# A two-layer graph network: 30 groups of 31 sorted and 22 plain tiles in place of 34 groups of 31 and 16

## The chip, the cores and the metric

The kernel runs on one core of a Trainium2 chip. Its time is the device time of one execution in microseconds (us); less is better. In what follows PE is TensorE (PEld its weight loads), DVE is VectorE, ACT is ScalarE, POOL is GpSimd and SP is SyncE, which here only issues DMAs.

## What is computed

There are 6250 nodes with 64 features and 206250 directed edges, sorted by their destination `dst`; every node has itself among its sources, so a node has 33 edges on average. Two layers follow each other, each on the normalised and rectified state `h = max(layernorm(x), 0)`, and each added to `x`:

```python
# layer 0, edge features of 16 columns
msg = relu(h[src] + (edge_attr_16 @ W_edge.T + b_edge))
agg = segment_sum(msg, dst)
z   = (h + agg) @ W1.T + b1
z   = relu(gamma * (z - mean(z)) * rsqrt(var(z) + 1e-5) + beta)   # over the nodes
x   = x + z @ W2.T + b2
# layer 1, edge features of 64 columns
Y   = relu(concat(h[src], edge_attr_64) @ M_W.T + M_b)
Z   = segment_sum(Y, dst)
x   = x + relu(concat(h, Z) @ U_W.T + U_b)
```

In both layers an edge's message is therefore relu(a row of a node table + a projected edge row), and the messages of a node are summed.

## The kernel before

The edges are cut into tiles of 128, padded to 1645 tiles. A group is 47 consecutive tiles (`BATCH`): 31 sorted tiles (`BUCKET`) and 16 plain ones (`PLAIN`). There are 34 such groups (`NB`), and a last part that holds only plain tiles (14 with edges in them), so 35 plain parts (`PARTS`). The two kinds of tiles get their node rows in different ways.

*Sorted tiles.* The 3968 edges of a group are put into 50 columns by `src % 50`, each with 128 slots. DVE ranks the edges of each column (`match_columns`, `rank_in_row`, `sum_columns`, `slots`), TensorE projects the edge features for both layers at once (`project`, L1205, 128 columns per tile), ACT copies the result into `stage` (`evacuate`, L909 and L912), and POOL writes each tile of `stage` into `edge_store` in DRAM by an indirect DMA of 128 rows (`scatter`, L768): 31 of them in a group. This is done in layer 0 only; layer 1 reads the same store. SP fills the store's group with zeros ahead of that (`fill`) and loads it back, sorted, behind it (`load_edges`). In a sorted group, a node row is then a product of TensorE: a 0/1 matrix that says which of the 125 nodes of a column each slot wants (`match_src` on DVE; kept for layer 1 in `src_store`) times the node table in three bf16 parts (`gather`, L1255 and L1256). The group is three turns ahead of its use (`AHEAD`).

*Plain tiles.* POOL fetches the node rows from the table in DRAM by an indirect DMA per tile (`gather_plain`, L798), 16 in a group in each of the two layers, into one of two row buffers. In layer 0 their edge features are projected by `project_plain` (L1205), copied by ACT to `plain_e` (`evacuate_plain`, L921), and layer 1's half is stored and loaded later.

*Units.* Work goes on in units of 8 columns (7 units for a sorted group: six of 8, one of 2) or 8 plain tiles (2 units). A turn of `dense_turn` has the seven units of the next sorted group and then the two units of the current plain part, nine steps (`NK`). In each step DVE adds the rows to the edge part and writes `pre` (two adds for a sorted unit, L1688 and L1691, one for a plain unit, L1707), then writes a 0/1 matrix of destinations `dst_match` (`match_dst`, L1676; 128 columns wide for sorted units, 72 for plain ones: `WINDOW` and `PLAIN_WINDOW`). ACT rectifies `pre` into `msg` (`relu`, L979), TensorE multiplies `msg` by `dst_match` and so sums the messages of a window of nodes (`scatter`, L1272), two steps behind DVE. `pre`, `msg` and `dst_match` have two slots each. A finished window is copied by ACT (`copy_window`), multiplied by a weight (`weight`, L1287) and added by DVE into the sums (`accumulate`, L1670).

*Order.* Each engine's order is written out by hand, and semaphores order the engines among themselves. POOL's order in layer 0 is: scatters of groups 0 to 2, and then for each turn `gather_plain(m)` and the scatters of group m + 3; in layer 1 only the gathers. Between them stand waits that hold POOL back: for row buffers (`plain_used`), for staged chunks (`evacuated_n`), and pacing waits on a step of the turn (`PAIR_STEPS`, one for each pair of gathers in layer 0; `CHUNK_STEPS`, one for each chunk of four scatters; `PAIR_UNITS`, in layer 1). SP's order in a turn (`turn`) is: store the source matrix, wait until a group's scatters have landed and load it (`next_edges`), attribute loads for the quarters of the group three ahead (`load`), fill, attribute load of the first plain unit, wait for the gathers of the turn and load the next indices (`next_plain_idx`), attribute load of the second plain unit, and so on.

A fallback (`general`) computes everything over all nodes; it is entered when a column of a group has over 128 edges or a window is too narrow for its nodes.

```python
def relu(layer, step, slot, nt):
    d = dense_sems[layer]
    act.wait_ge(d.scattered, step + 1)
    act.activation(msg[:, slot, 0:nt, :], pre[:, slot, 0:nt, :], ACT.Relu).then_inc(d.relu_done, 1)
```

`relu_done` starts at 2, so DVE's `wait_ge(d.relu_done, step + 1)` ahead of a step's add asks for the ReLU of two steps before.

Of the kernel before, what the change touches and what calls it, by code (L numbers as in the profile page):

```python
# [8 lines left out]
BF16 = mybir.dt.bfloat16  # L9
# [6 lines left out]
D = 64  # L16
# [22 lines left out]
PLAIN_WINDOW = 72  # L39
# [7 lines left out]
PLAIN_CHUNKS = [(t, min(CHUNK, PLAIN - t)) for t in range(0, PLAIN, CHUNK)]  # L47
NPC = len(PLAIN_CHUNKS)
# [12 lines left out]
PLAIN_UNITS = [(t, min(UNIT, PLAIN - t)) for t in range(0, PLAIN, UNIT)]  # L61
# [12 lines left out]
PAIR_STEPS = (-4, -3, -3, -2, -2, -1, -1, 0)  # L74
CHUNK_STEPS = (1, 1, 2, 2, 3, 3, 4, 4)

PAIR_UNITS = (0, 0, 1, 2, 3, 4, 5, 6)
# [39 lines left out]
assert NK % 2 == 1 and NL % 2 == 0 and FIRST_LOADS % 2 == 0 and NPC == 2 * NV and NV == 2 and LAST_TILES > UNIT  # L117
# [115 lines left out]
def build(nc, x, idx, dst, attr0, attr1, params, out):  # L233
# [8 lines left out]
    with ExitStack() as ctx:  # L242
# [35 lines left out]
        match_cols = BUCKET * NODE_COLS // 2  # L278
        ranking = sb("ranking", [P, counted_cols + match_cols + NB * BUCKET])
        counted = ranking[:, 0:counted_cols].rearrange("p (t j) -> p t j", j=RANK_COLS)  # L280
        col_match = ranking[:, counted_cols:counted_cols + match_cols].bitcast(BF16).rearrange("p (t j) -> p t j", j=NODE_COLS)
        column = ranking[:, counted_cols + match_cols:]
# [10 lines left out]
        ln_sum = sb("ln_sum", [NODE_P, NODE_COLS])  # L293
        ln_mean = sb("ln_mean", [NODE_P, NODE_COLS])
        ln_var = sb("ln_var", [NODE_P, NODE_COLS])
        ln_std = sb("ln_std", [NODE_P, NODE_COLS])
        ln_inv = sb("ln_inv", [NODE_P, NODE_COLS])
# [11 lines left out]
        dst_parts = sb("dst_parts", [P, GENERAL, 4])  # L309
# [5 lines left out]
        arena = sb("arena", [P, 2 * e_cols + turned_cols + max(turned_cols, 2 * TILES)])  # L315
        attr_cols = 2 * QUARTER * P
# [22 lines left out]
        attr_buf = cols(side, 0, attr_cols, KD).rearrange("k (s e) -> k s e", s=2)  # L339
# [20 lines left out]
        at += 2 * UNIT * D  # L360
# [140 lines left out]
        def _(sp):  # L501
            def load_attr(m, at, nt, slot):

                for rows_at, kd, attr in ((0, EDGE_DIM[0], attr0), (EDGE_DIM[0], EDGE_DIM[1], attr1)):
                    sp.dma_start(attr_buf[rows_at:rows_at + kd, slot, 0:nt * P],
                                 attr[bass.ds(m, 1), :, at * P:(at + nt) * P].rearrange("a d e -> (a d) e"))\
                        .then_inc(attr_landed[slot], 16)
# [9 lines left out]
            def load(m, q):  # L517
# [3 lines left out]
                else:  # L521
                    sp.wait_ge(plain_projected, (m - 1) * NPC + 2 * (q % 2 + 1))
# [3 lines left out]
                else:  # L526
                    load_attr(m, plain_at(m) + PLAIN_UNITS[q - NQ][0], UNIT, q % 2)
# [230 lines left out]
        def _(pool):  # L758
# [25 lines left out]
            def gather_plain(layer, n, s, paced=False):  # L784
# [64 lines left out]
        def _(act):  # L849
# [65 lines left out]
            def evacuate_plain(m, c, bank):  # L915
# [3 lines left out]
                act.wait_ge(dense_sems[0].plain_used, plain_units(m - 1, c // 2))  # L919
# [96 lines left out]
            def dense_turn(layer, n, s, more=False, first=False, last=False, bank=None):  # L1016
# [24 lines left out]
                for v, (t, nt) in enumerate(PLAIN_UNITS):  # L1041
# [4 lines left out]
                    if layer == 0:  # L1046
                        for c in range(2 * v, 2 * v + 2):
# [4 lines left out]
            def last_plain(layer, m):  # L1052
# [109 lines left out]
        def _(pe):  # L1162
# [46 lines left out]
            def project(m, s, c, slot, loads):  # L1209
# [9 lines left out]
                project_tiles(slot, c, nt, (s + 1 + c) % 2).then_inc(projected, 1)  # L1219
# [808 lines left out]
```

## Time and profile before

| | |
|---|---|
| time, median of 3 runs (lowest, highest) | 3043.65 us (3037.01, 3045.71) |
| the profiled execution's own time | 3040.69 us |
| its span, first to last instruction | 3038.8 us |
| PE busy | 1734.6 us (57%), 19647 matmuls |
| PEld busy | 1506.2 us (50%) |
| DVE busy | 1842.9 us (61%), 2944 instructions |
| ACT busy | 743.0 us (24%), 1745 instructions |
| POOL busy | 2253.5 us (74%), 2185 instructions |
| DMA, mean over the span | 205 GB/s, 695286 packets |
| mean granted TensorE clock | 0.742 of full speed |

Busy times leave out waits, and register, branch, semaphore and DMA-issuing instructions. POOL's indirect DMAs are counted, each for the time in which POOL works on it, not until its data have landed. The span has four parts: a start to about 149 us in which the first three groups are scattered and the node table is made, layer 0 up to about 2200 us, a passage between the layers (batch norm, second table) up to about 2270 us, and layer 1 with a short end. "Issue" in a list of waits is time in which the engine waited for nothing that the profile shows.

### The profile page before, as it was taken

The page shows a single profiled execution, that of the slowest core. Times are in us where ns is not written, and L with a number is a line of the kernel's source. Part 1 is how long each engine was busy: PE and PEld are TensorE (multiplying, and loading weights), DVE is VectorE, ACT ScalarE, POOL GpSimd, SP SyncE. Part 2 cuts the span into 40 slices and gives each one's busy share as a digit, 9 for nine tenths or more (in the row PEclk, how much of TensorE's full clock was granted, in tenths as well). Part 3 has the DMA queues.
Part 4 walks back from the last instruction along what each step waited for, and adds up shares of the span by engine and source line. Part 5 has one row for each costly group of instructions (what it writes and reads, how often), then busy time and mean ns, then how long its engine had stood idle before and what let it go on. Part 6 is the DMA issues. An engine that isn't in the chain of part 4 may idle for free. (4 is left out here: it accounts for less than half of the span.)

```text
span 3038.8 us, 60974 instructions
## 1 busy us (share of the span) xinstructions
PE 1734.6 (57%) x19647; PEld 1506.2 (50%) x19647; DVE 1842.9 (61%) x2944; ACT 743.0 (24%) x1745; POOL 2253.5 (74%) x2185
## 2 busy tenths in 40 slices
PE   4465555455554555545555455553657777777773
PEld 3354454345453454534555345543546665656562
DVE  7665546445554455544555445554459998898882
ACT  2322222112222122211222112221243332222220
POOL 5777777777777777777777777777716777777774
PEclk9866767667666676766767667667769999998995
DMA  8887776787776877778777787776539898898871
GB/s 276 229 241 216 219 210 205 193 216 223 219 209 191 220 230 214 206 193 221 228 216 204 196 223 227 214 203 159 152 85 241 222 223 203 211 219 200 208 170 45
DMA packets 695286, 621.65 MB, mean 205 GB/s; under 512 B 495876, under 2 KB 605432, under 8 KB 690736
## 3 DMA queue, kind: packets, MB, share of 16 engines
q1 hardware_dynamic: 604152, 403.49, 52.3%
q0 software_dynamic: 69440, 107.94, 12.3%
q10 hardware_dynamic: 21624, 109.32, 11.2%
q8 instruction: 40, 0.66, 0.1%
q14 instruction: 30, 0.25, 0.0%
HBM read 351.93 MB, written 268.62 MB: 204 GB/s over the span
## 5 line engine op out<-in xcount | busy, mean ns | idle before, releaser
L798 POOL DMA_INDIRECT gathered_rows<-node_table_l,plain_slot x1116 | 1116.7, 1001 | 362.2 <-issue 318.8
L768 POOL DMA_INDIRECT edge_store<-side,slot_idx x1054 | 1129.0, 1071 | 342.3 <-issue 325.5
L1205 PE MATMUL ps_p<-w_both,side 80*128 80x128 f32 x3228 | 593.5, 347 | 742.9 <-DMA side<-attr 622.4
L1676 DVE TENSOR_TENSOR arena<-par,dst_rel 128x1024 f32<-128x1024 f32 (+1 forms) x476 | 524.9, 1103 | 674.9 <-PE ps_w L1272 673.4
L1205 PEld LDWEIGHTS ps_p<-w_both,side 80*128 80x128 f32 x3228 | 528.1, 251 | 771.1 <-issue 585.8
L979 ACT ACTIVATE arena<-arena 128x512 f32<-128x512 f32 (+1 forms) x616 | 366.5, 595 | 2008.9 <-DVE arena L1691 972.4
L1272 PE MATMUL ps_w<-arena 128*64 128x128 f32 (+1 forms) x5708 | 421.1, 300 | 73.4 <-ACT arena L979 52.6
L1272 PEld LDWEIGHTS ps_w<-arena 128*64 128x64 f32 x5708 | 326.8, 163 | 123.4 <-DVE arena L1676 47.0
L1688 DVE TENSOR_TENSOR arena<-ps_g,arena 128x512 f32<-128x512 f32 (+1 forms) x476 | 297.0, 624 | 84.8 <-PE ps_g L1256 78.4
L1691 DVE TENSOR_TENSOR arena<-ps_g,arena 128x512 f32<-128x512 f32 (+1 forms) x476 | 301.9, 634 | 16.4
L1272 PE MATMUL ps_p<-arena 128*64 128x128 f32 x3332 | 248.3, 296 | 92.8 <-DVE arena L1676 80.5
L1255 PE MATMUL ps_g<-tab,src_rest 125*128 125x128 bf16 x1292 | 193.0, 253 | 162.4 <-DVE src_rest L1661 162.0
L1272 PEld LDWEIGHTS ps_p<-arena 128*64 128x64 f32 x3332 | 199.4, 147 | 116.9 <-ACT arena L979 103.2
L1255 PEld LDWEIGHTS ps_g<-tab,src_rest 125*128 125x128 bf16 x1292 | 143.7, 118 | 204.7 <-DVE src_rest L1661 184.9
L909 ACT ACTIVATE side<-ps_p 128x512 f32<-128x512 f32 (+1 forms) x272 | 156.4, 576 | 109.4 <-PE ps_p L1205 107.0
L1256 PE MATMUL ps_g<-tab,src_rest 125*128 125x64 bf16 x1292 | 183.1, 222 | 0.0
L1707 DVE TENSOR_TENSOR arena<-gathered_rows,plain_e 128x512 f32<-128x512 f32 x70 | 48.6, 694 | 172.3 <-ACT plain_e L921 144.6
L1256 PEld LDWEIGHTS ps_g<-tab,src_rest 125*128 125x128 bf16 x1292 | 137.9, 112 | 2.2
L1676 DVE TENSOR_TENSOR arena<-par,plain_rel 128x576 f32<-128x576 f32 x140 | 105.2, 751 | 7.7 <-PE ps_p L1272 7.3
L1595 DVE TENSOR_REDUCE col_sum<-ranking 128x50 bf16<-128x1550 bf16 x34 | 108.0, 3178 | 0.1
L1255 PE MATMUL ps_g<-tab,ranking 125*128 125x128 bf16 x850 | 99.8, 234 | 13.2 <-DVE tab L1518 9.5
L1707 DVE TENSOR_TENSOR arena<-gathered_rows,side 128x512 f32<-128x512 f32 x70 | 48.3, 689 | 86.5 <-DMA gathered_rows<-node_table_l,plain_slot 77.8
(139 smaller groups left out, 1892.2 us busy)
## 6 DMA issues: line engine op xcount, KB each, us to landing
edge_store<-zeros SPq DMA_DIRECT2D x34, 3300.0 KB
arena<-edge_store SPq DMA_DIRECT2D x34, 1650.0 KB, 11.1
side<-attr SPq DMA_DIRECT2D x172, 256.0 KB
arena<-edge_store SPq DMA_DIRECT2D x34, 1056.0 KB
src_rest<-mark_rows ACTq DMA_DIRECT2D x34, 832.0 KB
src_store<-src_rest SPq DMA_DIRECT2D x34, 832.0 KB
arena<-edge_store SPq DMA_DIRECT2D x34, 594.0 KB
plain_store<-plain_e SPq DMA_DIRECT2D x35, 512.0 KB
```

What stands on the lines that cost most here:

```text
L768: pool.indirect_dma_start(out=store, in_=stage[:, c, i, :], in_offset=None, out_offset=bass.IndirectOffsetOnAxis(ap=slot_idx[:, s, t + i:t ...
L798: pool.indirect_dma_start(out=rows[s][:, i, :], out_offset=None, in_=table[layer], in_offset=bass.IndirectOffsetOnAxis(ap=plain_slot[:, s, ...
L909: act.activation(stage[:, c, 0:nt, :].rearrange("p t (l r) -> p t l r", l=2)[:, :, :, 0:D], ps_p[(s + 1 + c) % 2][:, 0:nt * P].rearrange(" ...
L979: act.activation(msg[:, slot, 0:nt, :], pre[:, slot, 0:nt, :], ACT.Relu).then_inc(d.relu_done, 1)
L1205: last = pe.matmul(ps_p[bank][:, i * P:(i + 1) * P], attr_buf[:, slot, e:e + P], w_both[:, :], start=True, stop=True)
L1255: pe.matmul(ps_g[:, to:to + 2 * D], match, tab[:, j + t, 0:2, :].rearrange("p k d -> p (k d)"), start=True, stop=False)
L1256: last = pe.matmul(ps_g[:, to + D:to + 2 * D], match, tab[:, j + t, 2, :], start=False, stop=True)
L1272: mm = pe.matmul(sums[t % 2 * D:(t % 2 + 1) * D, 0:width], msg[:, slot, t, :], dst_match[:, slot, t, 0:width], start=(first and t <= 1), s ...
L1595: dve.tensor_reduce(col_sum[:, :], col_match[:, :, :].rearrange("p t j -> p j t"), AX_X, ALU.add).then_inc(col_summed, 1)
L1676: dve.tensor_tensor(dst_match[:, slot, 0:nt, 0:width], iota[:, 0:width].unsqueeze(1).broadcast_to([P, nt, width]), rel.unsqueeze(2).broadc ...
L1688: dve.tensor_tensor(pre[:, slot, 0:nt, :], parts[:, :, 0, :], edge[p][:, j:j + nt, at:at + D], ALU.add)\
L1691: dve.tensor_tensor(pre[:, slot, 0:nt, :], parts[:, :, 1, :], pre[:, slot, 0:nt, :], ALU.add).then_inc(d.rows_used, 1)
```

## The change

There are 30 groups of 53 tiles, 31 sorted and 22 plain, and a last part of 22 plain tiles. The plain tiles of a part are worked on in two units of 12 and 10 tiles (three chunks of projection each) in place of two of 8, and matched over 96 columns in place of 72. The buffers follow: `attr_buf` and `dst_match` become lists of regions of fitting size, `msg` has slots of 12 tiles, and `pre` has one slot of 12 tiles in place of two of 8. With one slot, DVE's add of a step waits for the ReLU of the step before (`step + 2`). The layer norm's small tiles and the fallback's `dst_parts` lie in `window`'s space. The pacing lists have 11 entries in place of 8.

```diff
-PLAIN = 16
+PLAIN = 22
 BATCH = BUCKET + PLAIN
-TILES = 1645
+TILES = 1643
...
-PLAIN_WINDOW = 72
+PLAIN_WINDOW = 96
+PLAIN_UNIT = 12
...
+UNIT_CHUNKS = PLAIN_UNIT // CHUNK
...
-PLAIN_UNITS = [(t, min(UNIT, PLAIN - t)) for t in range(0, PLAIN, UNIT)]
+PLAIN_UNITS = [(t, min(PLAIN_UNIT, PLAIN - t)) for t in range(0, PLAIN, PLAIN_UNIT)]
...
-PAIR_STEPS = (-4, -3, -3, -2, -2, -1, -1, 0)
+PAIR_STEPS = (-4, -4, -3, -3, -2, -2, -1, -1, 0, 0, 0)
 CHUNK_STEPS = (1, 1, 2, 2, 3, 3, 4, 4)
-PAIR_UNITS = (0, 0, 1, 2, 3, 4, 5, 6)
+PAIR_UNITS = (0, 0, 1, 1, 2, 3, 3, 4, 5, 5, 6)
...
-        ln_sum = sb("ln_sum", [NODE_P, NODE_COLS])
...
+        ln_sum, ln_mean, ln_var, ln_std, ln_inv = [
+            window[:, :, :].rearrange("p s w -> p (s w)")[0:NODE_P, i * NODE_COLS:(i + 1) * NODE_COLS] for i in range(5)]
...
-        attr_buf = cols(side, 0, attr_cols, KD).rearrange("k (s e) -> k s e", s=2)
+        attr_buf = [cols(side, 0, PLAIN_UNIT * P, KD), cols(side, PLAIN_UNIT * P, attr_cols - PLAIN_UNIT * P, KD)]
...
-        dst_match = cols(arena, at, 2 * UNIT * WINDOW).rearrange("p (s t w) -> p s t w", s=2, w=WINDOW)
-        at += 2 * UNIT * WINDOW
-        pre = cols(arena, at, 2 * UNIT * D).rearrange("p (s t d) -> p s t d", s=2, d=D)
-        at += 2 * UNIT * D
-        msg = cols(arena, at, 2 * UNIT * D).rearrange("p (s t d) -> p s t d", s=2, d=D)
+        match_cols = max(UNIT * WINDOW, PLAIN_UNIT * PLAIN_WINDOW)
+        dst_match = {width: [cols(arena, at + s * match_cols, tiles * width).rearrange("p (t w) -> p t w", w=width) for s in range(2)]
+                     for tiles, width in ((UNIT, WINDOW), (PLAIN_UNIT, PLAIN_WINDOW))}
+        at += 2 * match_cols
+        pre = cols(arena, at, PLAIN_UNIT * D).rearrange("p (t d) -> p t d", d=D)
+        at += PLAIN_UNIT * D
+        msg = cols(arena, at, 2 * PLAIN_UNIT * D).rearrange("p (s t d) -> p s t d", s=2, d=D)
...
-                    load_attr(m, plain_at(m) + PLAIN_UNITS[q - NQ][0], UNIT, q % 2)
+                    load_attr(m, plain_at(m) + PLAIN_UNITS[q - NQ][0], PLAIN_UNITS[q - NQ][1], q % 2)
...
-                act.activation(msg[:, slot, 0:nt, :], pre[:, slot, 0:nt, :], ACT.Relu).then_inc(d.relu_done, 1)
+                act.activation(msg[:, slot, 0:nt, :], pre[:, 0:nt, :], ACT.Relu).then_inc(d.relu_done, 1)
...
-                        for c in range(2 * v, 2 * v + 2):
+                        for c in range(UNIT_CHUNKS * v, UNIT_CHUNKS * (v + 1)):
                             project_plain(m, c, more, (bank + c) % 2)
...
-                dve.wait_ge(d.relu_done, step + 1)
+                dve.wait_ge(d.relu_done, step + 2)
...
-                    dve.tensor_tensor(pre[:, slot, 0:nt, :], parts[:, :, 0, :], edge[p][:, j:j + nt, at:at + D], ALU.add)\
+                    dve.tensor_tensor(pre[:, 0:nt, :], parts[:, :, 0, :], edge[p][:, j:j + nt, at:at + D], ALU.add)\
                         .then_inc(d.high_added, 1)
```

## Rows read from the trace of the kernel before

**Rows 1.** The page's costliest groups, POOL's two; columns as the line says.

```profile
L798 POOL DMA_INDIRECT gathered_rows<-node_table_l,plain_slot x1116 | 1116.7, 1001 | 362.2 <-issue 318.8
L768 POOL DMA_INDIRECT edge_store<-side,slot_idx x1054 | 1129.0, 1071 | 342.3 <-issue 325.5
```

**Rows 2.** Waits of POOL: waited for, us in total, times, longest us.

```profile
POOL edge_store L768 <- issue: 325.5, 1001, 20.7
POOL gathered_rows L798 <- issue: 318.8, 1046, 0.3
POOL gathered_rows L798 <- PE ps_g L1256: 17.2, 49, 2.5
```

**Rows 3.** POOL in order of time, a turn of layer 0: start, us, what, idle before.

```profile
1549.16 0.96 POOL L768 DMA_INDIRECT edge_store<-side,slot_idx  x1 [0.30 <-issue]
1550.42 0.97 POOL L798 DMA_INDIRECT gathered_rows<-node_table_l,plain_slot  x1 [0.30 <-issue]
1567.95 0.94 POOL L798 DMA_INDIRECT gathered_rows<-node_table_l,plain_slot  x1 [0.30 <-issue]
1569.20 1.91 POOL L798 DMA_INDIRECT gathered_rows<-node_table_l,plain_slot  x1 [0.31 <-PE ps_w L1272]
1571.41 1.00 POOL L768 DMA_INDIRECT edge_store<-side,slot_idx  x1 [0.30 <-issue]
```

**Rows 4.** POOL in order of time: first and last of each layer, and two waits.

```profile
22.35 1.93 POOL L768 DMA_INDIRECT edge_store<-side,slot_idx  x1 [20.68 <-issue]
...
2197.55 0.94 POOL L798 DMA_INDIRECT gathered_rows<-node_table_l,plain_slot  x1 [0.30 <-issue]
...
2269.32 0.96 POOL L798 DMA_INDIRECT gathered_rows<-node_table_l,plain_slot  x1 [14.38 <-DMA node_table_l<-side]
...
2296.92 0.94 POOL L798 DMA_INDIRECT gathered_rows<-node_table_l,plain_slot  x1 [6.08 <-DVE tab L1518]
...
2319.89 0.94 POOL L798 DMA_INDIRECT gathered_rows<-node_table_l,plain_slot  x1 [2.55 <-PE ps_g L1256]
...
3007.43 0.94 POOL L798 DMA_INDIRECT gathered_rows<-node_table_l,plain_slot  x1 [0.30 <-issue]
```

**Rows 5.** Windows for line 798: stretch and its length, POOL busy (count), clock, DMA.

```profile
140.00:2200.00 2060.00, 555.42 (x558) 0.68 0.74 209
2250.00:3010.00 760.00, 561.29 (x558) 0.90 0.82 195
```

**Rows 6.** DVE in order of time, beside the long gather of rows 3.

```profile
1569.06 1.23 DVE L1676 TENSOR_TENSOR arena<-par,dst_rel 128x1024 f32<-128x1024 f32 x1 [22.91 <-PE ps_w L1272]
```

**Rows 7.** DVE's groups by form, 2400 to 2800 us of layer 1.

```profile
L1676 DVE TENSOR_TENSOR arena<-par,dst_rel 128x1024 f32<-128x1024 f32 x118 | 143.4, 1215 | 0.0
...
L1676 DVE TENSOR_TENSOR arena<-par,plain_rel 128x576 f32<-128x576 f32 x38 | 28.6, 752 | 3.5 <-PE ps_p L1272 3.5
L1707 DVE TENSOR_TENSOR arena<-gathered_rows,side 128x512 f32<-128x512 f32 x39 | 26.9, 689 | 33.8 <-DMA gathered_rows<-node_table_l,plain_slot 33.8
L1676 DVE TENSOR_TENSOR arena<-par,dst_rel 128x256 f32<-128x256 f32 x20 | 8.3, 415 | 0.0
```

**Rows 8.** Windows, all engines: PE, PEld, DVE, ACT, POOL busy (count), clock, DMA.

```profile
2500.00:2800.00 300.00, 214.41 (x3406) 179.68 (x3408) 264.96 (x392) 87.71 (x186) 229.69 (x231) 0.93 0.90 211
```

**Rows 9.** DVE in order of time, a step of layer 1: add and match.

```profile
2600.49 0.69 DVE L1691 TENSOR_TENSOR arena<-ps_g,arena 128x512 f32<-128x512 f32 x1
2601.10 1.21 DVE L1676 TENSOR_TENSOR arena<-par,dst_rel 128x1024 f32<-128x1024 f32 x1
```

**Rows 10.** ACT in order of time, the ReLU of that step.

```profile
2601.29 0.63 ACT L979 ACTIVATE arena<-arena 128x512 f32<-128x512 f32 x1 [1.82 <-DVE arena L1691]
```

**Rows 11.** PE in order of time, layer 0: projection, plain scatter, wait for attributes.

```profile
1578.91 2.05 PE L1205 MATMUL ps_p<-w_both,side 80*128 80x128 f32 x16
...
1593.24 1.23 PE L1272 MATMUL ps_w<-arena 128*64 128x72 f32 x16
...
1627.91 2.07 PE L1205 MATMUL ps_p<-w_both,side 80*128 80x128 f32 x8 [18.47 <-DMA side<-attr]
```

**Rows 12.** ACT in order of time, layer 0: a plain chunk's copy.

```profile
1587.70 0.60 ACT L921 ACTIVATE plain_e<-ps_p 128x512 f32<-128x512 f32 x1 [0.25 <-PE ps_p L1205]
```

More of the change, by code:

```diff
@@ L116 @@
 assert NG == NU and GROUP == UNIT
-assert NK % 2 == 1 and NL % 2 == 0 and FIRST_LOADS % 2 == 0 and NPC == 2 * NV and NV == 2 and LAST_TILES > UNIT
+assert NK % 2 == 1 and NL % 2 == 0 and FIRST_LOADS % 2 == 0 and NPC == UNIT_CHUNKS * NV and NV == 2 and LAST_TILES > PLAIN_UNIT
 PARAMS = {}
@@ L277, in build @@
         counted_cols = (BUCKET + 1) * RANK_COLS
-        match_cols = BUCKET * NODE_COLS // 2
-        ranking = sb("ranking", [P, counted_cols + match_cols + NB * BUCKET])
+        marks_cols = BUCKET * NODE_COLS // 2
+        ranking = sb("ranking", [P, counted_cols + marks_cols + NB * BUCKET])
         counted = ranking[:, 0:counted_cols].rearrange("p (t j) -> p t j", j=RANK_COLS)
-        col_match = ranking[:, counted_cols:counted_cols + match_cols].bitcast(BF16).rearrange("p (t j) -> p t j", j=NODE_COLS)
-        column = ranking[:, counted_cols + match_cols:]
+        col_match = ranking[:, counted_cols:counted_cols + marks_cols].bitcast(BF16).rearrange("p (t j) -> p t j", j=NODE_COLS)
+        column = ranking[:, counted_cols + marks_cols:]
         equal = sb("equal", [P, 480], BF16)
@@ L314, in build @@
         e_cols = NODE_COLS * HALF_ROW
-        arena = sb("arena", [P, 2 * e_cols + turned_cols + max(turned_cols, 2 * TILES)])
-        attr_cols = 2 * QUARTER * P
+        dense_cols = 2 * max(UNIT * WINDOW, PLAIN_UNIT * PLAIN_WINDOW) + 3 * PLAIN_UNIT * D + EARLY * P // 2
+        arena = sb("arena", [P, 2 * e_cols + max(dense_cols, turned_cols + max(turned_cols, 2 * TILES))])
+        attr_cols = (PLAIN_UNIT + max(QUARTER, PLAIN - PLAIN_UNIT)) * P
         stage_cols = len(CHUNKS) * CHUNK * ROW
@@ L521, in load @@
                 else:
-                    sp.wait_ge(plain_projected, (m - 1) * NPC + 2 * (q % 2 + 1))
+                    sp.wait_ge(plain_projected, (m - 1) * NPC + UNIT_CHUNKS * (q % 2 + 1))
                 sp.sem_inc(released, 1)
@@ L790, in gather_plain @@
                     pool.sem_inc(released, 1)
-                    for i in range(v * UNIT, v * UNIT + nt):
+                    for i in range(v * PLAIN_UNIT, v * PLAIN_UNIT + nt):
                         if paced and layer == 0 and i % 2 == 0:
@@ L1060, in last_plain @@
                     if layer == 0:
-                        for c in range(2 * v, 2 * v + 2):
+                        for c in range(UNIT_CHUNKS * v, UNIT_CHUNKS * (v + 1)):
                             evacuate_plain(m, c, c % 2)
@@ L1199, in prefix, with project_tiles @@
                 pe.matmul(ps_p[s][:, 0:NODE_COLS], lower_b[:, :], col_sum[:, :], start=True, stop=True).then_inc(prefixed, 1)
-            def project_tiles(slot, c, nt, bank):
+            def project_tiles(slot, at, nt, bank):
                 for i in range(nt):
-                    e = (c % 2 * CHUNK + i) * P
-                    last = pe.matmul(ps_p[bank][:, i * P:(i + 1) * P], attr_buf[:, slot, e:e + P],
+                    e = (at + i) * P
+                    last = pe.matmul(ps_p[bank][:, i * P:(i + 1) * P], attr_buf[slot][:, e:e + P],
                                      w_both[:, :], start=True, stop=True)
@@ L1218, in project @@
                         pe.wait_ge(plain_staged, plain_chunks(m - (AHEAD + 1), NPC - 1))
-                project_tiles(slot, c, nt, (s + 1 + c) % 2).then_inc(projected, 1)
+                project_tiles(slot, c % 2 * CHUNK, nt, (s + 1 + c) % 2).then_inc(projected, 1)
             def project_first(m, s, c):
@@ L1225, in project_plain @@
             def project_plain(m, c, more, bank):
-                q, nt = NQ + c // 2, PLAIN_CHUNKS[c][1]
+                q, nt = NQ + c // UNIT_CHUNKS, PLAIN_CHUNKS[c][1]
                 pe.wait_ge(attr_landed[q % 2], attr_loads(m, q) * 32)
@@ L1332, in dense_turn @@
                     if layer == 0:
-                        for c in range(2 * v, 2 * v + 2):
+                        for c in range(UNIT_CHUNKS * v, UNIT_CHUNKS * (v + 1)):
                             project_plain(m, c, more, (bank + c) % 2)
@@ L1341, in last_plain @@
                     if layer == 0:
-                        for c in range(2 * v, 2 * v + 2):
+                        for c in range(UNIT_CHUNKS * v, UNIT_CHUNKS * (v + 1)):
                             project_plain(m, c, False, c % 2)
@@ L1702, in plain_step @@
                 if layer == 0:
-                    dve.wait_ge(plain_staged, plain_chunks(m, 2 * v + 1))
+                    dve.wait_ge(plain_staged, plain_chunks(m, UNIT_CHUNKS * v + UNIT_CHUNKS - 1))
                 else:
                     dve.wait_ge(plain_l1_landed[s], n * 16 + 16)
-                dve.wait_ge(d.relu_done, step + 1)
-                dve.tensor_tensor(pre[:, slot, 0:nt, :], rows[s][:, t:t + nt, :], plain_part[layer][s][:, t:t + nt, :],
+                dve.wait_ge(d.relu_done, step + 2)
+                dve.tensor_tensor(pre[:, 0:nt, :], rows[s][:, t:t + nt, :], plain_part[layer][s][:, t:t + nt, :],
                                   ALU.add).then_inc(d.plain_used, 1)
```

22 lines of the change are left out of this document (9 added, 13 removed).

## The prediction

> **What bounds the kernel now.** I read the costliest groups first. POOL issues 2170 indirect DMAs, 1054 scatters into the bucket store and 1116 gathers of plain rows. Their own time plus the idle before them is 1129.0 + 342.3 + 1116.7 + 362.2 = 2950 us of a 3038.8 us span [rows 1]. The question is then whether POOL waits for others or only for itself. The list of waits answers it: nearly all of the idle time is put down to "issue", in 2047 pieces that are 0.3 us each except one of 20.7 at the start [rows 2]. The order of time shows the same: a gather of 0.94 us, 0.30 us of nothing, the next gather, and the 0.30 us are there also where a turn passes from scatters to gathers and back [rows 3]. So an indirect DMA occupies POOL for its duration plus 0.3 us, in layer 0 and in layer 1, and POOL is never late for another reason. From its first scatter at 22.35 to the end of the last gather of layer 0 at 2198.5 are 2176.1 us, and from 2269.32 to 3008.4 in layer 1 are 739.1; in layer 1 two short waits (6.08 and 2.55) are all it has beside that [rows 4]. Only about 124 us (22 at the start, 71 between the layers, 30 at the end) are not set by POOL. The chain of waits on the page ends early and wanders between engines; its shares mislead here, the gap-free queue does not.
>
> The terms follow from durations. A scatter: 1.071 + (342.3 - 20.7)/1053 = 1.376 us [rows 1, 4]. A gather: 555.42/558 = 0.995 in layer 0, 561.29/558 = 1.006 in layer 1 [rows 5], each with 318.8/1046 = 0.305 of issue [rows 2], so 1.300 and 1.311. Test: 1054 x 1.376 + 558 x 1.300 = 2175.7, against the 2176.1 just read.
>
> **The change part by part.** *Groups.* Scatters run once, in layer 0: 34 x 31 = 1054 become 30 x 31 = 930. Gathers run in both layers. Before, each layer gathers 34 x 16 and 14 in the last part, 558; afterwards 31 x 22 = 682, since the last part now holds 1612 - 30 x 53 = 22 tiles. Layer 0 thus issues 1612 indirect DMAs before and after; 124 scatters become 124 gathers: 124 x (1.300 - 1.376) = -9.4 us. Layer 1 only gains: 124 x 1.311 = +162.6 us.
>
> From that go the two waits of layer 1 [rows 4]. The one at 2296.92 is for the table's low part; 22 gathers instead of 16 before it take 28.8 us from 2269.3, to 2298, so it is gone. The one at 2319.89 is for a gather of TensorE that then lies some 10 us ahead of POOL. That is 8.6 - 0.6 = -8.0 us. Sum for layer 1: +154.6.
>
> *What fewer groups remove elsewhere* (four turns of ranking, matching, filling the store, loading edges, DVE's and TensorE's seven units per layer) is worth nothing on the path, because POOL goes on without a gap beside it. It would be worth a full turn each if POOL were not the cover; that is a rival below.
>
> *Plain units of 12 and 10 tiles over 96 columns.* DVE's forms of layer 1 give about 1.04 ns for each further element: 256, 576 and 1024 elements take 415, 752 and 1215 ns [rows 7]. Add and match of a turn's two units take 2 x (0.689 + 0.752) = 2.88 us now and, for adds of 768 and 640 and matches of 1152 and 960 elements, about 0.96 + 1.35 + 0.82 + 1.15 = 4.28 then: +1.4 us a turn. In layer 1 DVE is busy 264.96 of 300 us [rows 8], 18.5 of a turn of 16 x 1.311 = 21.0 us. Then it is 19.9 of 22 x 1.311 = 28.8. Covered. In layer 0 a turn goes from 63.5 to 71.3 us by POOL (22 x 1.300 + 31 x 1.376). TensorE gets 6 more projected tiles (12 matmuls at 2.05/16 to some 0.24 us, 1.5 to 2.8 us) and 6 wider scatters (1.23/16 x 96/72 each, 0.6 us), ACT two more evacuations of 0.60 [rows 11, 12], DVE 1.4: at most 6 us in a row. The second plain unit's attributes are issued by SP behind the landing of the gathers, which end 6 x 1.3 = 7.8 us later, but the turn is as much longer. TensorE stands idle 18.47 us in each such turn, waiting for an attribute load queued on SP behind POOL's scatters [rows 11]; some 12 us of that stay. Covered; were it not, POOL's scatters would wait for staged chunks, which is late next.
>
> *One input buffer for the ReLU.* DVE may start a step's add only when the ReLU of the step before is done; behind the waiting add stand the match of the same step and all that DVE does later. Now the add ends at 2601.18, the ReLU runs from 2601.29 to 2601.92, and DVE's match until 2602.31 [rows 9, 10]: the ReLU is over 0.4 us before DVE wants the buffer, and both need the same older scatter. Bounds: 0, and the whole ReLU with its start exposed in all 9 steps, 9 x (0.63 + 0.11) = 6.7 us a turn. I take 0: even 19.9 + 6.7 = 26.6 lies below the 28.8 of POOL.
>
> *Pacing lists.* They hold back POOL at earlier steps of the other engines; where they stand now, no gap is over 0.31 [rows 3]. Bounds: 0 and perhaps 0.5 us for each of 61 turns, 30 us; I take 0, as in the rows. *Layer-norm and fallback buffers* only move. The fallback over all nodes is not entered: counted from the reference's inputs, the widest sorted group spans 124 of 128 nodes and the widest plain part 90 of 96.
>
> *The two ends.* Behind a layer's last gather one unit of 10 tiles instead of 6 runs alone: add and match 1.97 instead of about 1.16 us, ReLU and scatter some 0.5 us more: +1.3 us twice, +2.6.
>
> Sum: -9.4 + 154.6 + 2.6 = +147.8 us. The profiled execution took 3040.69 us (its span is 3038.8, 1.9 lies around it), 3 us below the median of 3043.65. That gives 3188.5 by its own time and 3191.5 on the median; I write 3190.
>
> **A rule on the stretch.** Gathers have a floor of 0.94 us and are longer when they start beside certain DVE work: one that begins at 1569.20, 0.14 us into a match of 1.23 us, lasts 1.91 [rows 3, 6]. The Trainium skill, "SBUF — State Buffer", section "Who interferes with whom", says that a DVE instruction with two SBUF inputs shuts out a GpSimd instruction that reads SBUF for its whole length. By this rule the stretch follows DVE's time in such forms, not the number of gathers. Layer 1 has now 34 x (6 x 1.215 + 0.415 + 2.88) = 360 us of them [rows 7] and afterwards 30 x 7.7 + 31 x 4.28 = 364, so the 35 us of stretch would stay, an added gather would cost the floor of 1.249 us, and the sum would be 7.7 us lower, 3182. The trace agrees in that instance, but I keep the mean of the rows.
>
> **Rivals.** *A: the turn is the unit of cost (other side).* If DVE's and TensorE's turn set the pace and POOL merely ran along, fewer turns would be faster. Layer 1: 34 x 21.0 to 30 x (21.0 + 1.4), -42 us; layer 0: 34 x 63.5 to 30 x (63.5 + 6), -74; together about 2925. For it: DVE is at 88% in layer 1 and only 2.5 us of a turn are to spare. Against it: it needs gaps of over 0.3 us in POOL's queue, and there are none in either layer. It decides from the point where DVE's turn exceeds 28.8 us in layer 1 or the others' 71 us in layer 0.
>
> *B: the single buffer and the wider units lengthen a turn of layer 1 beyond POOL's.* It takes 31 us instead of 19.9: every ReLU exposed (6.7) and 4.4 more where ReLU waits for TensorE's scatter. Price 30 x (31 - 28.8) = 66 on top, 3256. For it: add, ReLU and scatter then form one chain with a queue in each. Against it: the 0.4 us of slack in a step and the 8.9 us in a turn.
>
> *C: the added gathers hide.* The change would do in layer 1 only what it does in layer 0, swap DMAs, and end near -9.4 + 2.6, 3037. It would need POOL idle in layer 1 for 160 us; the rows show 8.
>
> **Numbers.** Forecast 0.87, A 0.04, B 0.07, C 0.02. About 0.3%, 9 us, is what a measurement of this kernel can tell from no change: faster 0.05 (A and half of C), same 0.01, slower 0.94. The range: downwards the stretch shrinks with the groups (-10 in layer 0), gathers at the floor (-8), no end cost (-3), a run at the fast end (-7): 3162, I write 3160. Upwards the pacing (30) and a little of B: 3225. That leaves out A, C and most of B.
>
> **What would show it.** POOL's list must show 930 scatters near 1.07 us, 1364 gathers near 1.00, gaps of 0.30 and no wait of note; layer 0 from the first scatter to the last gather about 2167 us, layer 1 about 893. DVE's idle time in layer 1 must grow from 2.5 to some 9 us a turn, ending on gathered rows. A gap of over 1 us in POOL's queue once a turn, released by TensorE or by ACT, would speak for B; a shorter layer 1 would show the whole reading wrong.

## The result, and the profile after

The changed kernel takes 3210.63 us (median of 8 runs, 3205.51 to 3212.69) against 3040.07 us for the kernel before (8 runs, 3037.01 to 3054.38): ratio 1.0552, 95% interval 1.0536 to 1.0568. It is 171 us slower. The forecast was 3190 in 3160 to 3225. The profiled execution took 3203.89 us, just below the fastest of these, with a span of 3201.8 us; against the span before that is +163.0, and the sum of the prediction was +147.8.

POOL's two groups on the page after, in the columns of [rows 1]:

```profile
L800 POOL DMA_INDIRECT gathered_rows<-node_table_l,plain_slot x1364 | 1391.8, 1020 | 428.4 <-issue 404.7
L770 POOL DMA_INDIRECT edge_store<-side,slot_idx x930 | 989.5, 1064 | 303.9 <-issue 299.6
```

The counts are those worked out. A scatter lasts 1.064 us against 1.071 [rows 1], but a gather 1.020 against 1.001: the first sign of what the prediction missed. The waits of POOL after, columns as in [rows 2]:

```profile
POOL gathered_rows L800 <- issue: 404.7, 1328, 0.3
POOL edge_store L770 <- issue: 299.6, 916, 20.7
POOL side L837 <- DVE window L1485: 48.7, 7, 27.6
POOL gathered_rows L800 <- DMA node_table_l<-side: 13.0, 1, 13.0
POOL gathered_rows L800 <- PE ps_g L1258: 9.1, 30, 0.3
```

POOL still waits for nobody: every wait beside the start and the passage between the layers is 0.3 us. The two short waits of layer 1 [rows 4] are gone, as forecast. POOL in order of time, its first and last indirect DMA in each layer:

```profile
22.33 2.01 POOL L770 DMA_INDIRECT edge_store<-side,slot_idx  x1 [20.66 <-issue]
...
2198.38 0.94 POOL L800 DMA_INDIRECT gathered_rows<-node_table_l,plain_slot  x1 [0.30 <-issue]
...
2267.76 0.95 POOL L800 DMA_INDIRECT gathered_rows<-node_table_l,plain_slot  x1 [13.04 <-DMA node_table_l<-side]
...
3169.72 0.94 POOL L800 DMA_INDIRECT gathered_rows<-node_table_l,plain_slot  x1 [0.30 <-issue]
```

Layer 0 takes 2177.0 us from first to last, against 2176.1 [rows 4]; layer 1 takes 902.9, against 739.1. The passage and the end are 1.7 us shorter together. So +0.9 + 163.8 - 1.7 = +163.0: between these two executions all of the loss lies in layer 1. The other 7.6 us of the medians' 170.6 were not profiled; in the three other runs below that leave layer 0 of the change as it is, that layer takes 2180.4 to 2183.0 us. Line 800 in windows, columns as in [rows 5]:

```profile
140.00:2205.00 2065.00, 696.48 (x682) 0.66 0.69 193
2250.00:3180.00 930.00, 695.35 (x682) 0.81 0.64 154
```

In layer 0 a gather now lasts 1.021 us and not 0.995, in layer 1 1.020 and not 1.006 [rows 5]. The other engines got slacker, as [rows 8] against this line of the same stretch shows (PE, PEld, DVE, ACT, POOL busy, clock, DMA):

```profile
2500.00:2800.00 300.00, 174.17 (x2526) 148.75 (x2528) 204.80 (x278) 66.08 (x134) 230.97 (x227) 0.81 0.69 163
```

DVE falls from 265 to 205 us of 300, and it waits some 9 us a turn for gathered rows (its waits in that stretch: waited for, us, times, longest):

```profile
DVE arena L1709 <- DMA gathered_rows<-node_table_l,plain_slot: 96.1, 11, 9.9
```

**Where the unforecast part is.** In layer 1 the longer gathers stand beside DVE's plain units. POOL in order of time, one turn and a bit:

```profile
2706.99 0.94 POOL L800 DMA_INDIRECT gathered_rows<-node_table_l,plain_slot  x1 [0.30 <-issue]
2708.24 1.51 POOL L800 DMA_INDIRECT gathered_rows<-node_table_l,plain_slot  x1 [0.30 <-issue]
...
2725.14 1.64 POOL L800 DMA_INDIRECT gathered_rows<-node_table_l,plain_slot  x1 [0.30 <-issue]
2727.09 1.27 POOL L800 DMA_INDIRECT gathered_rows<-node_table_l,plain_slot  x1 [0.30 <-issue]
```

and DVE at the same times:

```profile
2707.78 1.15 DVE L1678 TENSOR_TENSOR arena<-par,plain_rel 128x960 f32<-128x960 f32 x1
...
2725.01 0.96 DVE L1709 TENSOR_TENSOR arena<-gathered_rows,side 128x768 f32<-128x768 f32 x1
2726.19 1.36 DVE L1678 TENSOR_TENSOR arena<-par,plain_rel 128x1152 f32<-128x1152 f32 x1 [0.22 <-PE ps_p L1274]
```

A gather that starts while such an instruction runs ends 0.81 to 0.82 us after that instruction does, in each of the three (2709.75 after 2708.93, 2726.78 after 2725.97, 2728.36 after 2727.55); one that starts outside takes 0.94. Over the whole of layer 1 the excess that stands beside plain adds and matches grew from 16 to 43 us; beside the sorted matches it fell from 19 to 8. The excess of all indirect DMAs over 0.942 us (gathers) and 0.956 us (scatters), which I call stretch, is summed, to about 1 us, from the order of time of each run in this table, beside the length of each layer by POOL:

| kernel | layer 0, us | stretch | layer 1, us | stretch |
|---|---|---|---|---|
| before | 2176.1 | 150 | 739.1 | 35 |
| changed | 2177.0 | 153 | 902.9 | 52 |
| changed, 18 of 22 gathers in layer 1 | 2183.0 | 159 | 745.0 | 45 |
| changed, 14 of 22 gathers in layer 1 | 2181.6 | 158 | 633.2 | 44 |
| changed, 16 of 22 gathers in layer 0 | 1958.6 | 152 | 903.5 | 53 |
| changed, constant row in PSUM | 2180.4 | 157 | 857.8 | 6.5 |
| before, one ReLU buffer | 2173.9 | 148 | 757.7 | 54 |
| before, 96 columns | 2191.7 | 165 | 751.4 | 47 |
| before, constant row in PSUM | 2178.7 | 151 | 710.0 | 6 |
| before, row in PSUM and one buffer | 2171.2 | 146 | 715.9 | 11 |
| before, row and prefix in PSUM | 2176.4 | 148 | 712.7 | 6.5 |

### The profile page after: what moved, and what is told of

Read it like the earlier page. It is cut to its first block, busy times and chain, and to the rows that moved or that the text cites. A ratio compares the mean times of both kernels' runs of the same rounds, so it can differ in the third digit from the quotient of the medians.

```text
span 3201.8 us, 56893 instructions
## 1 busy us (share of the span) xinstructions
PE 1748.0 (55%) x18491; PEld 1524.7 (48%) x18491; DVE 1736.9 (54%) x2624; ACT 716.0 (22%) x1615; POOL 2389.1 (75%) x2309
## 4 chain that ended last, share of the span: by engine, by line
POOL 46%; issue 19%; PE 14%; DVE 10%; DMA 6%; SPq 2%; ACT 1%; POOLq 1%; DVEq 1%; ACTq 0%
POOL edge_store L770 25%; POOL gathered_rows L800 22%; DVE arena L1678 4%; PE ps_w L1274 4%; PE ps_p L1274 3%; PE ps_g L1257 3%; PE ps_p L1207 2%; DMA gathered_rows<-node_table_l,plain_slot 2%; DVE arena L1690 2%; DMA side<-attr 2%; SPq L507 2%; PE ps_g L1258 1%; DVE arena L1693 1%; PE ps_c L1289 1%; DVE col_sum L1597 0%
## 5 line engine op out<-in xcount | busy, mean ns | idle before, releaser
L800 POOL DMA_INDIRECT gathered_rows<-node_table_l,plain_slot x1364 | 1391.8, 1020 | 428.4 <-issue 404.7
L770 POOL DMA_INDIRECT edge_store<-side,slot_idx x930 | 989.5, 1064 | 303.9 <-issue 299.6
L1678 DVE TENSOR_TENSOR arena<-par,dst_rel 128x1024 f32<-128x1024 f32 x420 | 463.7, 1104 | 657.6 <-PE ps_w L1274 656.4
L1274 PE MATMUL ps_w<-arena 128*64 128x128 f32 (+1 forms) x5784 | 478.6, 326 | 260.9 <-DVE arena L1678 232.7
L1274 PEld LDWEIGHTS ps_w<-arena 128*64 128x64 f32 x5784 | 382.8, 175 | 308.1 <-DVE arena L1678 209.8
L1690 DVE TENSOR_TENSOR arena<-ps_g,arena 128x512 f32<-128x512 f32 x420 | 262.3, 624 | 83.5 <-PE ps_g L1258 78.5
L1693 DVE TENSOR_TENSOR arena<-ps_g,arena 128x512 f32<-128x512 f32 x420 | 266.5, 634 | 14.5
L1274 PE MATMUL ps_p<-arena 128*64 128x128 f32 (+1 forms) x2944 | 222.6, 300 | 80.8 <-DVE arena L1678 65.4
L1678 DVE TENSOR_TENSOR arena<-par,plain_rel 128x1152 f32<-128x1152 f32 x124 | 155.4, 1253 | 8.6 <-PE ps_w L1274 6.0
L911 ACT ACTIVATE side<-ps_p 128x512 f32<-128x512 f32 x240 | 138.0, 576 | 92.9 <-PE ps_p L1207 82.8
L923 ACT ACTIVATE plain_e<-ps_p 128x512 f32<-128x512 f32 x186 | 100.7, 560 | 145.7 <-PE ps_p L1207 124.8
```

The source lines that it names most:

```text
L770: pool.indirect_dma_start(out=store, in_=stage[:, c, i, :], in_offset=None, out_offset=bass.IndirectOffsetOnAxis(ap=slot_idx[:, s, t + i:t ...
L800: pool.indirect_dma_start(out=rows[s][:, i, :], out_offset=None, in_=table[layer], in_offset=bass.IndirectOffsetOnAxis(ap=plain_slot[:, s, ...
L911: act.activation(stage[:, c, 0:nt, :].rearrange("p t (l r) -> p t l r", l=2)[:, :, :, 0:D], ps_p[(s + 1 + c) % 2][:, 0:nt * P].rearrange(" ...
L1274: mm = pe.matmul(sums[t % 2 * D:(t % 2 + 1) * D, 0:width], msg[:, slot, t, :], dst_match[width][slot][:, t, :], start=(first and t <= 1), ...
L1678: dve.tensor_tensor(dst_match[width][slot][:, 0:nt, :], iota[:, 0:width].unsqueeze(1).broadcast_to([P, nt, width]), rel.unsqueeze(2).broad ...
L1690: dve.tensor_tensor(pre[:, 0:nt, :], parts[:, :, 0, :], edge[p][:, j:j + nt, at:at + D], ALU.add)\
```

## The experiments

My theory was that POOL's count of indirect DMAs sets the time, with the stretch as the open remainder; the rival was that the single ReLU buffer and the wider units lengthen a turn.

### Layer 1 with as many gathers as before

```diff
-                    for i in range(v * PLAIN_UNIT, v * PLAIN_UNIT + nt):
+                    for i in range(v * PLAIN_UNIT, v * PLAIN_UNIT + nt - 2 * layer):
```

The counts that wait for them follow.

> The changed kernel, but in layer 1 each plain part leaves out the gathers of the last two tiles of each unit (18 of 22 are fetched, 558 in all as before the change; the other rows keep what layer 0 left there). Everything else of the change stays: one ReLU buffer, units of 12 and 10, 96 columns, 30 turns. Theory (POOL's count of indirect DMAs sets the time): 124 x (1.018 + 0.305) = 164 us less than the changed kernel, about 3047, and within 10 us of the kernel before; layer 1 from first to last gather near 740. Rival (the single buffer and the wider units lengthen the turns): the time stays above 3170, and gaps of over 1 us appear in POOL's queue.

3052.71 us, 157.9 less than the changed kernel; against the kernel before 1.0061 (1.0041 to 1.0080). POOL's gathers in layer 1:

```profile
L802 POOL DMA_INDIRECT gathered_rows<-node_table_l,plain_slot x558 | 571.7, 1025 | 187.5 <-issue 164.4 <-DMA node_table_l<-side 14.2 <-PE ps_g L1260 8.8
```

With everything else of the change in place, 124 gathers are worth 157.9 us, 1.27 each, and the only gap of over 0.31 us inside a layer is one of 3.8 us early in layer 1. The count carries the loss. Two things are left: the kernel is still 16 us slower than before, and 1.27 is less than the mean of 1.32.

### One ReLU buffer alone

```diff
-        pre = cols(arena, at, 2 * UNIT * D).rearrange("p (s t d) -> p s t d", s=2, d=D)
+        pre = cols(arena, at, UNIT * D).rearrange("p (t d) -> p t d", d=D)
...
-                dve.wait_ge(d.relu_done, step + 1)
+                dve.wait_ge(d.relu_done, step + 2)
```

> The kernel before with one part of the change alone: one buffer for the ReLU's input, and DVE's add waits for the ReLU of the step before. Theory (the ReLU is over before DVE wants the buffer, and POOL covers the rest): no change, 3040, within 9 us; DVE's waits on the ReLU below 1 us a turn. Rival (the add, the ReLU and TensorE's scatter become one chain): up to 6.7 us a turn of layer 1, of which POOL covers 2.5: 34 x 4.2 = 143 us more, 3180.

3056.49 us against 3036.58 for the kernel before, measured beside it: 1.0067 (1.0043 to 1.0092). My "no change" was wrong, and so was the rival's 143 us. The 19 us are all in layer 1 (757.7 against 739.1) and all stretch (54 against 35); POOL has no new wait:

```profile
L798 POOL DMA_INDIRECT gathered_rows<-node_table_l,plain_slot x558 | 580.1, 1040 | 191.9 <-issue 158.8 <-DMA node_table_l<-side 14.4 <-PE ps_g L1256 12.4
```

How a wait of 0.1 us on DVE reaches POOL is seen at the start of a turn, where the first sorted unit follows the second plain one. The kernel before, DVE and then POOL, and the same match and gather one turn later:

```profile
2615.90 0.75 DVE L1676 TENSOR_TENSOR arena<-par,plain_rel 128x576 f32<-128x576 f32 x1
2616.57 0.68 DVE L1688 TENSOR_TENSOR arena<-ps_g,arena 128x512 f32<-128x512 f32 x1
...
2617.89 1.22 DVE L1676 TENSOR_TENSOR arena<-par,dst_rel 128x1024 f32<-128x1024 f32 x1
...
2639.22 1.22 DVE L1676 TENSOR_TENSOR arena<-par,dst_rel 128x1024 f32<-128x1024 f32 x1
```

```profile
2616.50 0.97 POOL L798 DMA_INDIRECT gathered_rows<-node_table_l,plain_slot  x1 [0.30 <-issue]
2617.77 0.94 POOL L798 DMA_INDIRECT gathered_rows<-node_table_l,plain_slot  x1 [0.30 <-issue]
2619.02 0.94 POOL L798 DMA_INDIRECT gathered_rows<-node_table_l,plain_slot  x1 [0.30 <-issue]
...
2639.68 1.58 POOL L798 DMA_INDIRECT gathered_rows<-node_table_l,plain_slot  x1 [0.30 <-issue]
```

and with one buffer:

```profile
2624.43 0.75 DVE L1676 TENSOR_TENSOR arena<-par,plain_rel 128x576 f32<-128x576 f32 x1
2625.28 0.69 DVE L1688 TENSOR_TENSOR arena<-ps_g,arena 128x512 f32<-128x512 f32 x1
...
2626.62 1.22 DVE L1676 TENSOR_TENSOR arena<-par,dst_rel 128x1024 f32<-128x1024 f32 x1
```

```profile
2625.63 0.94 POOL L798 DMA_INDIRECT gathered_rows<-node_table_l,plain_slot  x1 [0.30 <-issue]
2626.88 1.77 POOL L798 DMA_INDIRECT gathered_rows<-node_table_l,plain_slot  x1 [0.30 <-issue]
```

Before, 11 of 32 such turns go as the first one: the gather starts 0.12 us ahead of the match and goes through untouched. In 20 it goes as in the second: the gather starts 0.46 us into the match and lasts 1.58. With one buffer the add waits 0.1 us for the ReLU of the short plain step (2625.28, after a match that ended at 2625.18), where before it started 0.08 us ahead of that match's end, and the sorted match comes 2.19 us behind the plain one in place of 1.99. In 25 of 32 turns the gather now starts about 0.26 us into it and lasts 1.77, and no turn goes untouched. Beside this first sorted match the stretch of layer 1 grew from 13 to 24 us, and beside the plain adds from 13 to 23. Why the untouched turns are gone, and how the plain adds come to meet more gathers, no run shows.

### The constant row in PSUM, in layer 1

```diff
+        iotas = [iota, ps_p[1][:, 0:WINDOW]]
...
+            dve.tensor_copy(iotas[1], iota).then_inc(iota_copied, 1)
+            dve.wait_ge(iota_copied, 1)
             first_group(1)
...
-                dve.tensor_tensor(dst_match[width][slot][:, 0:nt, :], iota[:, 0:width].unsqueeze(1).broadcast_to([P, nt, width]),
+                dve.tensor_tensor(dst_match[width][slot][:, 0:nt, :], iotas[layer][:, 0:width].unsqueeze(1).broadcast_to([P, nt, width]),
```

The match compares each tile's destinations with a row 0, 1, 2, ... The edit reads that row from a bank that nothing uses in layer 1, so that a match has one SBUF input; it was made to the changed kernel and to the kernel before.

> The changed kernel, but in layer 1 the constant row that the destination match compares with is read from a PSUM bank that nothing else uses there, so that each match has one SBUF input and not two. Theory (the gathers' stretch above 0.94 us, 52 us in layer 1 of the changed kernel, comes from DVE instructions with two SBUF inputs that run when a gather starts): all but the plain adds' part goes, some 40 us, to about 3170; gathers of layer 1 at a mean near 0.96. Rival (the stretch comes with DVE's activity of any kind, or from the DMA queues): 3210, mean 1.018 as before.

> The kernel before with the same move of the constant row to PSUM in layer 1. Theory: of 35 us of stretch in layer 1 some 27 go, 3013; a turn of POOL is then 16 x 1.26 = 20.2 us, still above DVE's 18.5. This would be faster than both kernels. Rival (stretch not from the two SBUF inputs): 3040. A third possibility: reading PSUM makes the match slower than the 1.215 us for 1024 elements, and DVE's turn passes POOL's: then 3040 or more, with POOL waiting.

3164.38 us, 46 less than the changed kernel; and 3015.66 us, 0.9945 of the kernel before (0.9922 to 0.9967), faster than both kernels. Gathers of layer 1, first in the changed kernel with the row in PSUM:

```profile
L802 POOL DMA_INDIRECT gathered_rows<-node_table_l,plain_slot x682 | 650.2, 953 | 221.9 <-issue 203.9 <-DMA node_table_l<-side 14.4 <-PE ps_g L1260 3.7
```

then in the kernel before with it:

```profile
L800 POOL DMA_INDIRECT gathered_rows<-node_table_l,plain_slot x558 | 532.5, 954 | 191.9 <-issue 156.0 <-DMA node_table_l<-side 14.4 <-PE ps_g L1258 11.3
```

The stretch of layer 1 falls from 52 to 6.5 us and from 35 to 6, more than the 40 and 27 expected; nearly all that is left stands beside the plain adds, which still read two operands from SBUF. The match itself is no slower, by form as in [rows 7], the kernel before with the row in PSUM:

```profile
L1678 DVE TENSOR_TENSOR arena<-ps_p,dst_rel 128x1024 f32<-128x1024 f32 x123 | 149.3, 1214 | 0.0
```

So the stretch is not DVE's activity in general, nor the DMA queues: it goes with the second SBUF input. The kernel before shows it without an edit: of its 558 gathers in layer 1, 202 start beside a DVE add that reads one operand from PSUM, and none of them lasts over 0.95 us; all 133 that last over 0.99 start beside an instruction with two SBUF inputs. One of the 202, DVE and then POOL:

```profile
2619.74 0.69 DVE L1691 TENSOR_TENSOR arena<-ps_g,arena 128x512 f32<-128x512 f32 x1
2620.27 0.95 POOL L798 DMA_INDIRECT gathered_rows<-node_table_l,plain_slot  x1 [0.30 <-issue]
```

The Trainium skill, "SBUF — State Buffer", section "Who interferes with whom", states that a DVE instruction with two SBUF inputs contends with a GpSimd instruction that reads SBUF, and that one with at most one SBUF input, outside the 2-port modes, does not contend. The traces agree, 1.020 against 0.953, if an indirect DMA counts as such a reader. The same section reports a probe in which `tensor_tensor` did not stall a DMA; here it held up gathers and scatters alike, and the measurement decides.

### One buffer and the row in PSUM together

> The kernel before with the single ReLU buffer and, in layer 1, the constant row of the match in PSUM, both together. The single buffer alone cost some 20 us, all in layer 1, with no wait in POOL's queue and 19 us more of stretched gathers. Theory (the buffer shifts DVE by some 0.1 us at the start of a turn, so that a match has begun when the next gather starts, and that gather stands still): with one SBUF input in the match the loss is gone, 3016 as with the move of the row alone, within 9 us; layer 1 near 711, mean gather near 0.95. Rival (the buffer's wait itself lengthens the turn): 3016 + 20 = 3036.

3012.62 us, 0.9917 (0.9896 to 0.9938), level with the row alone within the scatter of the runs. DVE's wait of 0.1 us is still there:

```profile
2620.55 0.75 DVE L1678 TENSOR_TENSOR arena<-ps_p,plain_rel 128x576 f32<-128x576 f32 x1
2621.41 0.69 DVE L1690 TENSOR_TENSOR arena<-ps_g,arena 128x512 f32<-128x512 f32 x1
```

but most of it no longer reaches POOL: layer 1 is 6 us longer than with the row alone, where it was 19 longer, and 5 of these 6 are stretch (11 against 6), mostly beside the plain adds. The single buffer costs through the stretch.

### 96 columns alone

```diff
-PLAIN_WINDOW = 72
+PLAIN_WINDOW = 96
```

> The kernel before with plain tiles matched over 96 columns and not 72, one part of the change alone; each plain match has 768 elements, not 576, some 0.2 us longer. Theory (only stretch can reach POOL): 68 matches a layer, of which the 61 in layer 0 and 44 in layer 1 beside a stretched DMA cost at most 0.2 us more each: 0 to 20 us more, 3047. Rival (the width matters for TensorE's or DVE's turn): none is the bound, so no change at all, 3038.

3063.24 us, 1.0074 (1.0057 to 1.0091): 25 us more than the 3038.56 of the kernel before beside it, above the 20 that I had as the upper end. The profiled execution is the slowest of the five, 3070.04; in it layer 1 is 12 us longer than in the kernel before and layer 0 some 15. POOL's two groups over the whole span:

```profile
L768 POOL DMA_INDIRECT edge_store<-side,slot_idx x1054 | 1146.5, 1088 | 343.8 <-issue 333.4 <-ACT side L912 4.9 <-PE ps_w L1272 2.4
L798 POOL DMA_INDIRECT gathered_rows<-node_table_l,plain_slot x1116 | 1125.9, 1009 | 362.3 <-issue 320.0 <-PE ps_g L1256 16.6 <-DMA node_table_l<-side 14.4
```

The bound was too narrow because it gave each plain match only its own added 0.2 us; the match also moves what comes after it, and the stretch beside the sorted matches grew as well (26 against 19 us in layer 1). Together with the single buffer the effects do not add up: 19 and 12 us alone, 17 us in the changed kernel.

### The prefix product of layer 0 in PSUM

The edit is made to the kernel before with the row in PSUM; the copy of the prefix to SBUF goes.

```diff
-                dve.tensor_tensor(counted[:, 0:BUCKET, 0:NODE_COLS], prefix_rows[:, :].unsqueeze(1).broadcast_to([P, BUCKET, NODE_COLS]),
+                dve.tensor_tensor(counted[:, 0:BUCKET, 0:NODE_COLS], ps_p[s][:, 0:NODE_COLS].unsqueeze(1).broadcast_to([P, BUCKET, NODE_COLS]),
```

> The kernel before with the row in PSUM in layer 1 and, in layer 0, the product of column prefix and column match reading the prefix straight from its PSUM bank in place of an SBUF copy, so that this product too has one SBUF input. Theory: its stretch in layer 0 (33 gathers and scatters, 19 us) goes: 3016 - 17 = about 2999. Rival (the held time only moves to the next instruction with two SBUF inputs, since POOL meets another one later): 3016.

3012.64 us, 0.9910 (0.9894 to 0.9927), not to be told from the row in PSUM alone; layer 0 is 2176.4 us long with a stretch of 148. The rival was right. The product lasts 1.77 us as before; the 15 us of stretch that stood beside it are gone, and beside the sorted matches of layer 0 the stretch rose from 78 to 89: POOL met the next instruction with two SBUF inputs. With the kernel of the section before last it is the fastest here that computes everything, 26 us under the kernel before, but its own edit shows no gain.

### Fewer gathers still in layer 1

```diff
-                    for i in range(v * PLAIN_UNIT, v * PLAIN_UNIT + nt):
+                    for i in range(v * PLAIN_UNIT, v * PLAIN_UNIT + nt - 4 * layer):
```

> The changed kernel, with 14 of 22 plain tiles of a part fetched in layer 1 (the last four of each unit are left out; 434 gathers). Theory (POOL's count sets the time until DVE's turn is longer): POOL's turn would be 14 x 1.32 = 18.5 us, DVE's is 413.43/600 x 29.1 = 20.0, so layer 1 stops following the count: 30 x 20.5 + 25 = 640 in place of 903, time about 2948. If the count alone went on to decide: 248 x 1.323 = 328 less, 2883. Rival (single buffer and wide units make a turn of 24 us or more): 3050 or more.

2941.59 us, with layer 1 at 633.2. Here the bound passes to DVE. Windows, all engines, and then POOL's waits:

```profile
2400.00:2800.00 400.00, 303.74 (x4932) 255.82 (x4934) 391.60 (x535) 127.91 (x258) 291.51 (x277) 0.95 0.89 222
```

```profile
POOL gathered_rows L802 <- issue: 327.8, 1042, 8.9
POOL gathered_rows L802 <- PE ps_g L1260: 38.7, 58, 2.5
POOL gathered_rows L802 <- DVE arena L1711: 19.6, 9, 5.0
```

DVE is busy 391.6 of 400 us and POOL now waits, up to 8.9 us at a time. That is what a POOL that isn't the bound looks like, and it puts the crossing in layer 1 between 14 and 18 gathers a turn for the changed turn; the change has 22. A turn of layer 1 then takes about 21 us (633.2/30), so neither the single buffer nor the wide units made that turn the bound of the changed kernel.

### The price of a gather in layer 0

```diff
+                    for i in range(v * PLAIN_UNIT, v * PLAIN_UNIT + nt - (3 if layer == 0 and not (isinstance(n, int) and n == 0) else 0)):
```

> The changed kernel, but in layer 0 the gathers of the last three tiles of each plain unit are left out after the first two turns (16 in a turn in place of 22, 174 fewer in all; the rows that stay in the buffers are used). What does a gather of layer 0 cost at the margin? By its mean in the changed kernel, 1.020 + 0.305: 174 x 1.325 = 230 us less, 2980. By its place (the last six of a turn stand beside DVE's busy stretch, 1.107 on average, and would go): 174 x 1.412 = 246, 2965. By the lock alone (the time that DVE holds is met by whichever DMA comes next, so that only the floor is saved): 174 x 1.249 = 217, 2994. Layer 0's length decides, 2177 to 2183 us in the runs of this layer so far.

2985.74 us. Layer 0 is 1958.6 us, 218 to 224 shorter than in the runs of this layer: 1.25 to 1.29 us for each of 174 gathers, from the floor's 217 to half-way to the mean's 230; the whole time fell by 225. POOL's groups over the whole span:

```profile
L802 POOL DMA_INDIRECT gathered_rows<-node_table_l,plain_slot x1190 | 1202.7, 1011 | 376.7 <-issue 350.7 <-DMA node_table_l<-side 14.4 <-PE ps_g L1260 7.6
L772 POOL DMA_INDIRECT edge_store<-side,slot_idx x930 | 1014.0, 1090 | 303.7 <-issue 295.2 <-PE ps_w L1276 4.9 <-ACT side L916 3.4
```

The gathers that left took little stretch with them: the scatters went from 1.064 to 1.090, and the stretch of layer 0 is 152 us, where it is 153 to 159 in the other runs of this layer. DVE's instructions hold up whichever DMA starts beside them.

## Why the prediction was right, and where it was not

*The bound.* Right. POOL's queue is free of gaps within the layers in the changed kernel and, but for the two named waits and one of 1 us, in the kernel before, and taking away exactly the added gathers takes away 157.9 of the 170.6 us.

*Layer 0, -9.4.* The step "124 scatters become 124 gathers: 124 x (1.300 - 1.376)" failed in size: +0.9 us in the profile. Mean durations do not travel with the DMAs. Fifteen of the sixteen gathers of a turn used to start in the 22.91 us in which DVE waits [rows 6], so their mean was low, and the scatters took the stretch of the busy part; of 22 gathers the last ones stand in the busy part themselves. With floors instead of means the swap is 124 x (1.249 - 1.261) = -1.5, and the stretch went from 150 to 153, and to 156 to 159 in three other runs of this layer.

*Layer 1, +154.6.* Measured +163.8. The lost waits are as forecast. The term that was mis-sized is the stretch: it was carried as 0.06 us for each added gather, 7.7 us in all, and it grew by 17. In the terms of the runs: 124 x 1.249 = 154.9 at the floor, -8.0 for the waits, +17 of stretch, 163.9.

*One buffer, "I take 0".* Right for the chain of add, ReLU and scatter, wrong for the time: alone it costs 19 us in the kernel before. The 0.4 us of slack was read in a step whose match takes 1.21 us; behind the matches of 0.42 and 0.75 us it is not there, and in the kernel before with one buffer DVE starts the next add 0.12 and 0.11 us after the match, twice a turn. The cover that I named, POOL's longer turn, hides DVE's work but not DVE's hold on POOL. In the changed kernel the first of these waits remains; the second is gone, since the plain match before it now takes 1.15 us. How much of the 17 us there is the buffer and how much the wider plain units stays open; the changed kernel with two buffers was not run.

*The rule on the stretch.* The prediction set it beside the mean: the stretch would follow the time in which DVE runs instructions with two SBUF inputs, and stay at 35 us in layer 1. In layer 0 the rule held (152 us with 174 gathers fewer). In layer 1 that time is by the prediction's sum 360 and 364 us, and the stretch is 52: what counts is the part of it in which a gather starts. A sorted step has a period of 2.46 us on DVE and two gathers take 2.50 on POOL, so the gathers slip past the matches (in the kernel before, 13 of the 19 us beside sorted matches stand at the first one of a turn); beside the plain units, where add and match follow each other, they do not. This reading rests on the order of time and on the buffer's shift; no run changed the period alone.

*The ends, +2.6.* -1.7 in the profile. The passage between the layers alone took from 65.4 to 72.1 us in the runs, so this term is not resolved.

*The sum and the range.* The misses in the profile are +10.3, +9.2 and -4.3, together the 15.2 us between 147.8 and 163.0. The range reached up to 3225 for pacing gaps and a little of B; neither came. That it held 3210.63, above the forecast for another reason, is in part luck. Downwards it let the stretch of layer 0 shrink by 10; it grew. (The working counted 0.6 us for six wider scatters of TensorE in layer 0; all 22 widen, which is 1.0, and nothing hangs on it.)

*Rivals.* A needed gaps in POOL's queue: none. B needed a turn of 31 us; it is about 21. C needed 160 us of idle POOL in layer 1.

## What to carry to other kernels

When an engine's queue has no gap but its own fixed one, count its instructions: fewer turns are worth nothing if the bound engine issues more. Price an added instruction at its floor, and look for its stretch in the other engine's instructions, not in the mean of its own kind. An edit that only shifts an engine off the bound can still cost, by what it then overlaps; reading one operand from PSUM removed most of that in layer 1 here and made the kernel before 21 us faster.

## What the runs showed of the hardware that was not expected

An indirect DMA of 128 rows occupies POOL 0.94 us (gather) or 0.96 us (scatter) and 0.30 us more before the next, also where the list of waits names TensorE for these 0.30 us, and costs 1.25 to 1.29 us at the margin. A gather that starts while DVE runs an instruction with two SBUF inputs ends 0.81 us after that instruction, if that is later than its own 0.94: in layer 1 of the two kernels this gives the end of 559 of 569 such gathers to 0.05 us. In these rows it costs up to 0.97 us (1.91 for a gather, [rows 3, 6]). A single buffer that moved DVE by 0.2 us at two places of a turn was worth 19 us in 3040.
